# Two attention layers in one kernel: side work dealt to other slots, ends and passage reordered, loads contiguous

**Profiler page.** The page is one execution under the profiler, slowest core; times in us unless marked ns, Lnnn a source line. Parts: engine busy times, 40 slices in busy tenths (PEclk is TensorE's granted clock), DMA queues, the critical chain, the costliest instruction groups (busy, mean ns, idle before and its releaser), DMA issues.

```text
span 500.6 us, 14531 instructions; the slowest of 8 cores (498.8 to 500.6 us)
## 1 busy us (share of the span) xinstructions
PE 465.7 (93%) x5337; PEld 281.7 (56%) x5337; DVE 329.5 (66%) x602; ACT 386.0 (77%) x721; POOL 303.3 (61%) x170
## 2 busy tenths in 40 slices
PE   6999999999899999899949899999999999999997
PEld 3354675557655666556525345755567555665663
DVE  2888695887678857736575876956754778573043
ACT  3957789888888997995638577887988889979830
POOL 7545578457755787674014565685478657878820
PEclk9999999999999999999988999999999999999999
DMA  7910140010000400100000101200100002000003
GB/s 169 313 25 5 37 131 3 22 24 2 2 4 23 126 2 3 66 2 3 1 1 1 43 1 23 64 3 4 38 4 3 3 22 65 3 3 3 1 22 148
DMA packets 10692, 17.76 MB, mean 35 GB/s; under 512 B 1408, under 2 KB 5504, under 8 KB 10624
## 3 DMA queue, kind: packets, MB, share of 16 engines
q1 hardware_dynamic: 10624, 16.83, 12.0%
HBM read 10.50 MB, written 2.10 MB: 25 GB/s over the span
## 4 chain that ended last, share of the span: by engine, by line
PE 72%; ACT 11%; issue 7%; DVE 5%; POOL 2%; DMA 2%; POOLq 0%; SPq 0%; ACTq 0%; DVEq 0%
PE g_bank L645 17%; PE s_bank L715 9%; PE s_bank L716 8%; PE m_bank L663 6%; PE o_bank L734 5%; PE o_bank L735 5%; PE o_bank L736 5%; ACT p_f L1018 4%; ACT p_hi L1019 4%; PE g_bank L670 3%; PE o_bank L663 2%; PE g_bank L769 2%; PE s_bank L670 2%; PE o_bank L769 2%; POOL p_lo L555 2%
## 5 line engine op out<-in xcount | busy, mean ns | idle before, releaser
L555 POOL TENSOR_TENSOR p_lo<-p_f,p_hi 128x1024 f16<-128x1024 f32 x126 | 269.7, 2144 | 127.8 <-ACT p_hi L1019 127.4
L1018 ACT ACTIVATE p_f<-s_bank 128x512 f32<-128x512 f32 x256 | 154.5, 604 | 51.5 <-PE s_bank L716 47.8
L1019 ACT ACTIVATE p_hi<-s_bank 128x512 f16<-128x512 f32 x256 | 154.7, 604 | 0.0
L1144 DVE TENSOR_REDUCE maxes<-m_bank 128x1 f32<-128x512 f32 x182 | 122.5, 686 | 34.6 <-PE m_bank L663 33.5
L715 PE MATMUL s_bank<-q_a,k_a 128*128 128x512 f16 x256 | 97.0, 379 | 10.9 <-ACT p_hi L1019 7.9
L734 PE MATMUL o_bank<-v,p_hi 128*128 128x65 f16 x960 | 99.2, 194 | 1.8 <-DVE o_pair L1165 0.8
L735 PE MATMUL o_bank<-v,p_hi 128*128 128x64 f16 x960 | 99.4, 193 | 0.0
L736 PE MATMUL o_bank<-v,p_lo 128*128 128x65 f16 x960 | 99.0, 193 | 0.0
L716 PE MATMUL s_bank<-q_b,k_b 128*128 128x512 f16 x256 | 96.8, 378 | 0.0
L734 PEld LDWEIGHTS o_bank<-v,p_hi 128*128 128x128 f16 x960 | 88.5, 97 | 11.7 <-issue 4.4
L735 PEld LDWEIGHTS o_bank<-v,p_hi 128*128 128x128 f16 x960 | 88.0, 99 | 7.2
(11 more groups left out here) (231 smaller groups left out, 746.8 us busy)
## 6 DMA issues: line engine op xcount, KB each, us to landing
w_in<-w_qkv SPq DMA_DIRECT2D x5, 768.0 KB, 7.5
x_f<-x SPq DMA_DIRECT2D x8, 256.0 KB, 8.2
proj_in<-w_proj SPq DMA_DIRECT2D x4, 512.0 KB, 5.5
k_b<-k_a SPq DMA_DIRECT2D x16, 128.0 KB, 2.3
q_a<-q_a SPq DMA_DIRECT2D x16, 128.0 KB, 2.3
out<-y SPq DMA_DIRECT2D x8, 256.0 KB, 2.1
y<-w_qkv SPq DMA_DIRECT2D x2, 768.0 KB, 11.2
w_in<-w_qkv SPq DMA_DIRECT2D x4, 192.0 KB, 6.2
```

What stands on the lines that cost most here:

```text
L555: pool.tensor_tensor(p_lo[:, u % 2, mt:mt + 2, :], p_f32[:, j % RING, :].rearrange("p (t n) -> p t n", t=2), p_hi[:, u % 2, mt:mt + 2, :], ...
L1018: act.activation(p_f32[:, j % RING, half_cols(T % 2)], s[:, :], ACT.Exp, scale=EXP_SCALE)
L1019: act.activation(p_hi[:, u % 2, T % MT, :], s[:, :], ACT.Exp, scale=EXP_SCALE).then_inc(p_made, 1)
L1144: dve.tensor_reduce(maxes[:, h, mh, nt:nt + 1], m[:, :], AX.X, ALU.max).then_inc(max_read, 1)
```

**Starting point.**

| what | value |
|---|---|
| time, median of 3 runs (lowest to highest) | 502.47 us (502.44 to 503.21) |
| the profiled execution's own time; its span on the slowest core | 502.12 us; 500.6 us (cores 498.8 to 500.6) |
| busy: TensorE, ScalarE, VectorE, GpSimd | 93%, 77%, 66%, 61% |
| granted TensorE clock, whole run; from 252 to 275 us | 0.993; 0.85 |
| TensorE busy from 0 to 14 us; 252 to 262 us | 8.64 of 14 us; 4.97 of 10 us |
| TensorE busy from 45 to 140 us; 140 to 240 us | 91.85 of 95 us; 93.59 of 100 us |
| TensorE busy from 290 to 390 us; 390 to 480 us | 95.72 of 100 us; 86.96 of 90 us |

**Task.**

```python
def _L0_conv_ref(x, w_qkv, w_proj, gamma, beta):          # x: 8 x 512 x 32 x 32, fp32
    xf = x.reshape(B, C, N)                                # C = 512, N = 1024, 8 heads of 64
    q, k, v = split(einsum('oc,bcn->bon', w_qkv, xf))
    attn = softmax(einsum('bhdn,bhdm->bhnm', q, k) * scale)
    out = einsum('bhnm,bhdm->bhdn', attn, v).reshape(B, C, N)
    out = einsum('oc,bcn->bon', w_proj, out)
    return group_norm(out, 8 groups) * gamma + beta + x    # statistics over 64 channels x 1024 columns

def _L1_conv_ref(x, norm_w, norm_b, qkv_w, qkv_b, proj_w, proj_b):
    h = group_norm(x) * norm_w + norm_b
    q, k, v = split(conv1x1(h, qkv_w, qkv_b))
    h = attention(q, k, v)                                 # as above
    return x + conv1x1(h, proj_w, proj_b)
```

**Patch.** Many of the slot tables have new numbers. Layer ends do the first nine matmuls of projection (2, 1) ahead of all the last sums, not between them. In the passage VectorE's steps follow a list of their own (`X1_STEPS`), one normalisation more goes to ScalarE, the addition to `c0` moves in `factors`, and the idle products behind the means go from 22 to 60. The last projection is made, added and stored in two halves of 256 columns. The host lays x and the qkv weights out so that each load of a tile is one contiguous piece of memory.

```diff
-QK_FIRST = (3, 1, 1)
+QK_FIRST = (3, 0, 0)
 OPEN_MAX_SLOTS = (0, 4)
-B_SLOTS = ((5, 12), (1, 12), (0, 12), (0, 10))
-SHIFT_B = (12, 12, 12, 12)
-A_SLOTS = ((15, 28), (13, 27), (13, 27))
+B_SLOTS = ((5, 12), (0, 10), (0, 12), (0, 11))
+SHIFT_B = (12, 10, 12, 11)
+A_SLOTS = ((15, 28), (12, 27), (13, 27))
...
-TURN_SLOTS = (None, (14, 16), (13, 15), (10, 11))
-V_SLOTS = ((16, 25), (16, 30), (18, 30))
-LAST_V_SLOTS = (0, 5)
+TURN_SLOTS = (None, (13, 16), (13, 15), (10, 11))
+V_SLOTS = ((15, 27), (16, 30), (16, 30))
+LAST_V_SLOTS = (0, 2)
...
-LATE_DIVIDE_SLOT, LATE_TURN_SLOT = 29, 30
+LATE_DIVIDE_SLOT, LATE_TURN_SLOT = 29, 31
...
-H_BY_ACT = ((1, 0), (0, 1), (1, 1), (2, 1), (3, 1))
+H_BY_ACT = ((1, 0), (3, 0), (0, 1), (1, 1), (2, 1), (3, 1))
...
-WARM_NEXT = (11, 22)
+WARM_NEXT = (11, 60)
...
+X1_STEPS = (("h", 0, 0), ("x1", 1, 0), ("low", 0, 0), ("x1", 2, 0), ("x1", 3, 0), ("low", 1, 0), ("h", 2, 0), ("low", 2, 0),
+            ("x1", 0, 1), ("low", 3, 0), ("x1", 1, 1), ("x1", 2, 1), ("x1", 3, 1))
...
-X1_BIAS_SLOTS = {11: 0, 13: 1, 15: 2, 17: 3}
-SUM_SLOTS = {2: 0, 3: 1, 5: 2, 7: 3}
+X1_BIAS_SLOTS = {2: 0, 4: 1, 6: 2, 8: 3}
+SUM_SLOTS = {2: 0, 4: 1, 5: 2, 7: 3}
 LAST_SUM_SLOTS = {29: (0,), 30: (1,), 31: (2, 3)}
-OPEN_WEIGHT_ACTS = {6: 0, 8: 1, 11: 2, 13: 3}
-OPEN_WEIGHT_MAXIMA = {3: 0, 8: 1, 9: 2, 10: 3}
+OPEN_WEIGHT_ACTS = {6: 0, 8: 1, 11: 2, 12: 3}
+OPEN_WEIGHT_MAXIMA = {5: 0, 6: 1, 9: 2, 10: 3}
 X_SUM_PAIR = 3
-X_SUM_SLOTS = {18: 0, 20: 1, 22: 2, 24: 3}
-X_SQUARE_SLOTS = {13: 0, 17: 1, 21: 2, 25: 3}
+X_SUM_SLOTS = {18: 0, 20: 1, 23: 2, 24: 3}
+X_SQUARE_SLOTS = {14: 0, 18: 1, 20: 2, 27: 3}
...
-    x = nc.dram_tensor("x", (C, N), F32, kind="ExternalInput").ap()
-    w_qkv = [nc.dram_tensor(f"w_qkv{n}", (C, 3 * C), F32, kind="ExternalInput").ap() for n in range(LAYERS)]
+    x = nc.dram_tensor("x", (NH, CT, P, COLS), F32, kind="ExternalInput").ap()
+    w_qkv = [nc.dram_tensor(f"w_qkv{n}", (PAIRS, CT, P, PW), F32, kind="ExternalInput").ap() for n in range(LAYERS)]
...
+        def last_banks(ot, nh):
+
+            return proj_bank(1, ot, nh), o_bank[0]
...
-                sp.dma_start(x_f32[:, k, half_cols(nh)], x[k * P:(k + 1) * P, half_cols(nh)]).then_inc(x_loaded[nh][k], 16)
+                sp.dma_start(x_f32[:, k, half_cols(nh)], x[nh, k]).then_inc(x_loaded[nh][k], 16)
...
-                sp.dma_start(stage(0, 0)[:, k, :], w_qkv[0][k * P:(k + 1) * P, pair_cols(0)]).then_inc(w_loaded[k], 16)
+                sp.dma_start(stage(0, 0)[:, k, :], w_qkv[0][0, k]).then_inc(w_loaded[k], 16)
...
-            for n, (ot, nh) in enumerate(PROJ_ORDER):
+            whole = [(*at, half_cols(at[1])) for at in PROJ_ORDER[:-1]]
+            ot, nh = PROJ_ORDER[-1]
+            parts = [(ot, nh, slice(nh * COLS + within.start, nh * COLS + within.stop)) for within in LAST_PARTS]
+            for n, (ot, nh, cols) in enumerate(whole + parts):
                 sp.wait_ge(out_ready, n + 1)
-                sp.dma_start(out[ot * P:(ot + 1) * P, half_cols(nh)], y[:, ot, half_cols(nh)]).then_inc(stored, 16)
-            sp.wait_ge(stored, 16 * CT * NH)
+                sp.dma_start(out[ot * P:(ot + 1) * P, cols], y[:, ot, cols]).then_inc(stored, 16)
+            sp.wait_ge(stored, 16 * (len(whole) + len(parts)))
...
+            def project_by_part(ot, nh):
+
+                terms = proj_terms(ot, nh, 0, CT)
+                for o, cols in zip(last_banks(ot, nh), LAST_PARTS):
+                    for k, (w, part) in enumerate(terms):
+                        last = pe.matmul(o[:, cols], w, part[:, cols], start=(k == 0), stop=(k == len(terms) - 1))
+                    last.then_inc(proj_made, 1)
...
             def close(L):
                 part, whole = 3 * (CT - 1), 3 * CT
-                for mt in range(1 + max(LAST_SUM_SLOTS[SLOTS - 1]), MT - 2):
-                    last_sum(L, mt)
                 pe.wait_ge(p_made, (L + 1) * ATT - 1)
                 project(L, 2, 1, 0, part)
-                for mt in range(MT - 2, MT):
+                for mt in range(1 + max(max(mts) for mts in LAST_SUM_SLOTS.values()), MT):
                     last_sum(L, mt)
                 pe.wait_ge(*free(("turn", L, PAIRS - 1, 0)))
                 project(L, 2, 0, part, whole)
...
                 for n, (ot, nh) in enumerate(PROJ_ORDER[2:]):
                     if n == 1:
                         pe.wait_ge(*free(("turn", L, PAIRS - 1, 1)))
-                    project(L, ot, nh, part if nh else 0, whole)
+                    if L and (ot, nh) == PROJ_ORDER[-1]:
+                        project_by_part(ot, nh)
+                    else:
+                        project(L, ot, nh, part if nh else 0, whole)
...
+            def finish(ot, nh, part=0, within=slice(0, COLS)):
+                dve.wait_ge(proj_made, CT * NH + PROJ_INDEX[ot, nh] + part + 1)
                 dve.wait_ge(x1_biased, ot + 1)
-                cols = half_cols(nh)
-                dve.scalar_tensor_tensor(out=y[:, ot, cols], in0=proj_bank(1, ot, nh)[:, :], scalar=UNSCALE,
+                cols = slice(nh * COLS + within.start, nh * COLS + within.stop)
+                bank = last_banks(ot, nh)[part]
+                dve.scalar_tensor_tensor(out=y[:, ot, cols], in0=bank[:, within], scalar=UNSCALE,
                                          in1=x_f32[:, ot, cols], op0=ALU.mult, op1=ALU.add).then_inc(out_ready, 1)
...
-                need(link(dve.tensor_tensor(p1p1, inverse, p1p1, ALU.mult)))
-                eighth = link(dve.tensor_tensor(c0, p1p1, c0, ALU.add))
+                scaled = link(dve.tensor_tensor(p1p1, inverse, p1p1, ALU.mult))
...
-                need(max(eighth, ninth))
+                need(scaled)
+                need(link(dve.tensor_tensor(c0, p1p1, c0, ALU.add)))
...
-            for n, at in enumerate(X1_ORDER):
-                if at not in H_BY_ACT:
+            for what, *at in X1_STEPS:
+                if what == "h":
                     normalise(*at)
-                if n + 1 < len(X1_ORDER):
-                    residual(*X1_ORDER[n + 1])
-                if at not in LOW_BY_POOL:
+                elif what == "x1":
+                    residual(*at)
+                else:
...
-        w = np.asarray(w).reshape(3, tiles, P, c)
-        return np.ascontiguousarray(w.transpose(3, 1, 0, 2).reshape(c, 3 * c))
+        w = np.asarray(w).reshape(3, tiles, P, tiles, P)
+        return np.ascontiguousarray(w.transpose(1, 3, 4, 0, 2).reshape(tiles, tiles, P, 3 * P))
+
+    def by_half(image):
+
+        return np.ascontiguousarray(np.asarray(image).reshape(tiles, P, -1, COLS).transpose(2, 0, 1, 3))
```

More of the change, by code:

```diff
@@ L65 @@
 WARM_OPEN = (18, 14)
-WARM_NEXT = (11, 22)
+WARM_NEXT = (11, 60)
 X1_ORDER = ((0, 0), (1, 0), (2, 0), (3, 0), (0, 1), (1, 1), (2, 1), (3, 1))
+X1_STEPS = (("h", 0, 0), ("x1", 1, 0), ("low", 0, 0), ("x1", 2, 0), ("x1", 3, 0), ("low", 1, 0), ("h", 2, 0), ("low", 2, 0),
+            ("x1", 0, 1), ("low", 3, 0), ("x1", 1, 1), ("x1", 2, 1), ("x1", 3, 1))
 FROM_PSUM = ((0, 0), (1, 0), (0, 1), (1, 1), (2, 1), (3, 1))
 X1_BIAS_PAIR = 1
-X1_BIAS_SLOTS = {11: 0, 13: 1, 15: 2, 17: 3}
-SUM_SLOTS = {2: 0, 3: 1, 5: 2, 7: 3}
+X1_BIAS_SLOTS = {2: 0, 4: 1, 6: 2, 8: 3}
+SUM_SLOTS = {2: 0, 4: 1, 5: 2, 7: 3}
 LAST_SUM_SLOTS = {29: (0,), 30: (1,), 31: (2, 3)}
-OPEN_WEIGHT_ACTS = {6: 0, 8: 1, 11: 2, 13: 3}
-OPEN_WEIGHT_MAXIMA = {3: 0, 8: 1, 9: 2, 10: 3}
+OPEN_WEIGHT_ACTS = {6: 0, 8: 1, 11: 2, 12: 3}
+OPEN_WEIGHT_MAXIMA = {5: 0, 6: 1, 9: 2, 10: 3}
 X_SUM_PAIR = 3
-X_SUM_SLOTS = {18: 0, 20: 1, 22: 2, 24: 3}
-X_SQUARE_SLOTS = {13: 0, 17: 1, 21: 2, 25: 3}
+X_SUM_SLOTS = {18: 0, 20: 1, 23: 2, 24: 3}
+X_SQUARE_SLOTS = {14: 0, 18: 1, 20: 2, 27: 3}
 QKV, PROJ = "qkv", "proj"
[L79 to L83, removed]
[3 rows of a table removed]
+WEIGHT_SETS = (((0, 0), (QKV, 0, 2), (18, 20, 22, 24)), ((0, 1), (QKV, 0, 3), (3, 5, 7, 9)), ((0, 1), (QKV, 1, 0), (20, 22, 24, 26)), ((0, 2), (PROJ, 0), (4, 6, 22, 24)), ((0, 2), (QKV, 1, 1), (8, 10, 18, 20)), ((0, 3), (QKV, 1, 2), (5, 8, 10, 13)), ((1, 0), (QKV, 1, 3), (18, 20, 22, 24)), ((1, 2), (PROJ, 1), (4, 6, 22, 24)))
+LOW_SLOTS = (((19, 0), (21, 0), (23, 0), (25, 2)), ((4, 2), (6, 2), (8, 2), (10, 2)), ((22, 1), (23, 2), (25, 2), (27, 2)), ((5, 2), (7, 0), (23, 2), (25, 2)), ((10, 1), (11, 0), (19, 2), (21, 0)), ((8, 2), (11, 2), (12, 2), (14, 2)), ((19, 0), (21, 0), (23, 0), (25, 2)), ((5, 2), (7, 0), (23, 2), (25, 2)))
 def spread(pieces, first, last):
@@ L109, in build_program @@
     VW, VL = 136, 72
+    LAST_PARTS = (slice(0, COLS // 2), slice(COLS // 2, COLS))
     assert (MT, NH, 2 * NH * MT) == (8, 2, SLOTS)
     nc = bass.Bass("TRN2", target_bir_lowering=False)
-    x = nc.dram_tensor("x", (C, N), F32, kind="ExternalInput").ap()
-    w_qkv = [nc.dram_tensor(f"w_qkv{n}", (C, 3 * C), F32, kind="ExternalInput").ap() for n in range(LAYERS)]
+    x = nc.dram_tensor("x", (NH, CT, P, COLS), F32, kind="ExternalInput").ap()
```

(20 more changed lines are left out.)

**After the run.** New time over old: 0.9744, so faster.

The changed kernel took 490.05 us (median; 489.81 to 490.14) beside 502.47 us for the kernel before on the same chip (502.44 to 503.21); the ratio on record is 0.9744, 95% interval 0.9728 to 0.976. That is 12.4 us faster, four times the gain that was forecast.

The account below looks back on a forecast made before the run. TensorE was taken to set the end almost everywhere, with its gaps and slow clock to be won. Passage 1.1, layer ends 0.8, last addition and store 0.4, opening 0.5 and slots 0.4 made 3.2 us: 499.3 us, range 497.0 to 501.9.

Parts of the forecast that it names:

- the term for the new slots: Side work dealt anew against 7.9 us of waits for ScalarE's exponentials, in 20 short pieces: 0.4 us won.
- The passage: Between layers 0 and 1: 60 idle products bring full clock, first 24 products end at 265.5 us: 1.1 us won.
- The ends of the layers and the last store: Nine matmuls fill TensorE's waits for GpSimd's low parts, 0.8 us; last addition and store halved, 0.4 us.
- The opening: Start of kernel, waiting 8.2 us for loads of x: contiguous pieces may give 0.5 us, the least certain term.
- The way to a slower time: All eight pairs: qk products and maxima one slot earlier hold up scores, 0.6 us each, 504 us; slower given 0.09.

**Why the prediction was wrong.**

The sign was right and the size was not: 499.3 us was forecast, with 497.0 us as the lowest bound, and 490.05 us came, 12.4 us less than before.

The step that failed was the term for the new slots. The prediction took the 7.9 us that TensorE is seen to wait for ScalarE's exponentials as all there was to win, said that shifting work moves waits as often as it ends them, and put 0.4 us on it. The slots are the main cause of the outcome: the kernel before with the new slot tables alone took 494.31 us beside 501.99 us, 7.7 us less, and the changed kernel with the old tables took 498.35 us, 3.6 us less. Three things were wrong in that step.

- The sum of waits was too small a measure. A 512-column matmul shows 0.38 us in the records, but the next can start 0.215 us after it, so each wait is shown up to 0.16 us short. The Trainium skill has the ground for this ("Perfetto Trace Analysis", "Summary: the profiler window per engine type": the end that the profiler reports for a TensorE instruction is an estimate); the trace agrees by those two numbers. Counted from start to start against the closest spacing of the same kind of matmul, TensorE lost 34.9 us in the eight pairs before and 27.0 us after (sum of the medians over the cores): 8.0 us less, where the listed idle time fell by 4.4 us, from 15.9 to 11.5 (medians again).
- Waits for VectorE were left out. Between the first and the last scores they fell as much as those for ScalarE: from 5.1 to 2.9 us, beside 7.9 to 5.7 us. With maxima, products and transposes put back alone they were 5.7 us, and the layers grew by 3.3 us; some 0.8 us of that is a spread between the cores in the first pair of layer 0, where half of them waited for nothing that the trace names.
- Moving work does not merely move waits. With two score banks the slower of TensorE and ScalarE sets the pace over any few slots, so ScalarE's side work costs little where TensorE has plenty to do and holds TensorE up where it has not. With the four bias additions of 1.15 us put back alone, from slots holding 1.7 to 2.2 us of matmuls to slots of 0.65 to 1.8 us, pair 1 of layer 1 took 2.7 us longer. With the squares of x on ScalarE and the high and low parts of later weights put back alone, layer 0 took 2.6 us longer; about half of it is a low part on VectorE that ran into GpSimd's and took 2.46 us, not 0.56, so that TensorE waited 1.42 us for VectorE's next step. This could have been read beforehand: in the trace of before, ScalarE's bias addition at 360.58 us and the 1.27 us wait that ends at 362.98 us stand side by side.

The other terms were about right or too small. The passage was put at 1.1 us, by full clock for the first products, and gave 1.5 us: with 22 idle products instead of 60 it is 1.5 us longer, and on the slowest core the first twelve products are 0.42 us apart instead of 0.215. The working misread a row. It let the first 24 products before end at about 266.6 us, but the matmul that starts at 266.42 us is the 18th; the 24th is this one:

```profile
267.72 0.38 PE L769 MATMUL g_bank<-x_hi,w_lo 128*128 128x512 f16 x1
```

With 0.215 us for it the 24 end at 267.9 us, and the same working gives 2.4 us; the passages of the two slowest cores, before and after, differ by 2.1 us (54.2 to 52.1). That 60 idle products would end just before the first product was true on five cores (6.71 us); on three the clock fell soon after they had begun (8.38 us), and the passage there is 0.35 us longer. The ends of the layers and the last store were put at 1.2 us: the stretch from the last scores of layer 1 to the end lost 1.0 us, or 1.5 us (22.4 to 20.9) with the old slot tables, where the late transposes stay ahead of it; the 1.2 us of waits for GpSimd went. The opening, up to the first scores, was put at 0.5 us and gave 1.4: 0.65 us remain with the old slot tables and new loads, 0.4 us with the new tables and old loads.

The way to a slower time, products and maxima one slot early that hold up the scores in all pairs, did not come: with the new tables alone no pair was longer than before. In the changed kernel pair 0 of layer 1 took 50.9 us, 0.25 us longer than before, but with the tables alone it took 50.2 us, 0.4 us less; so it is not the tables by themselves, and what it is stays open.

**What to carry to other kernels.**

Where two engines run in step over a ring of two buffers, make a table by slot of each one's work, not a sum over the kernel: side work belongs where the other engine's slot is long. Measure lost time on TensorE from start to start, since the listed waits show less than half of it here. After dealing work anew, look for single instructions that took several times their usual length; those are collisions and can be moved by one place in the order.

**What the runs showed of the hardware that was not expected.**

- A VectorE subtraction with two operands in SBUF does not run beside GpSimd's. Of the 40 low parts of weights in the changed kernel's trace, which usually last 0.55 to 0.69 us, none lay wholly inside one of GpSimd's 2.13 us subtractions; those that began while one ran ended 0.4 to 0.6 us after it, and took up to 2.46 us. The Trainium skill has this ("SBUF — State Buffer", "Who interferes with whom": a VectorE instruction with two SBUF inputs contends with a GpSimd instruction that reads SBUF); the trace agrees by these numbers.
- On three of eight cores the granted clock fell 0.1 to 0.9 us after the 60 idle products had begun, and 60 took 8.38 us instead of 6.71. Ahead of them TensorE had stood idle for 0.7 and 1.1 us with two short matmuls between, on all eight cores alike, and the clock was back while the idle products still ran. In the kernel before it fell about this place on five cores. Why on some cores and not on the others is open.
- In the kernel with 22 idle products, six cores stalled at the start of pair 1 of layer 1: TensorE waited 2.2 to 2.7 us, and the last slot of pair 0 was 1.4 to 2.0 us longer than in the changed kernel. There a 16 KB packet of instructions started within 0.65 us of a 2 KB transfer of shift rows, and that transfer's last packet ended 1.1 to 1.6 us after its first began, 0.04 us behind the instruction packet. On the two cores where the instruction packet came 2.0 us or more later the transfer took 0.08 us, and nothing stalled. On all six cores the clock also fell, in this wait or within 0.9 us behind it (0.59 to 0.63 us for the next matmuls on the slowest core), and the next two slots took some 1.5 us longer. That fewer idle products moved the fetch into this place is likely, since in the changed kernel it came 0.8 to 1.2 us ahead of the transfer on every core, but no run moved it by itself. The Trainium skill calls such a fetch mostly hidden ("Runtime: NRT & Kernel Launch", "Instruction fetch mechanics"); here the measurement differs where it met a small transfer that TensorE waited for.
